# Relational graph layer: edge table built by one-hot matmuls instead of 160 scatters through memory

### Which function is being tuned?

```python
def reference(x, src, dst, edge_type_8, weight, root, bias, w_gate, b_gate):
    # x [1250, 1024] f32, 20000 edges, 8 relations; f32 throughout
    h = jnp.maximum(_layernorm(x, axis=-1), 0.0)
    u = h @ root + bias
    for r in range(8):
        mask = (edge_type_8 == r).astype(h.dtype)
        sums = segment_sum(h[src] * mask[:, None], dst, num_segments=n)
        cnt = segment_sum(mask, dst, num_segments=n)
        u = u + (sums / jnp.maximum(cnt, 1.0)[:, None]) @ weight[r]
    z = jnp.concatenate([u, h], axis=1) @ w_gate + b_gate
    return x + jnp.tanh(u) * z + h * (1.0 - z)
```

### What was edited?

The position of an edge is split into a low part (row of the table, 0 to 127) and a high part (column, 0 to 343). For each of the 160 columns c of the edge arrays, GpSimd makes a 125x128 matrix that holds the source at the low part, VectorE makes one that holds the target and a 125x344 one-hot of the high part, and TensorE multiplies the two by the one-hot and accumulates into PSUM banks 4 and 5: the two tables. Two such steps follow each k of the GEMM in slots 17 to 26 (NBUF = 4 buffers of each matrix). VectorE copies the tables out in slot 26. The scatters, the table in memory and its load are gone. The first group is summed from half slot 59 on instead of 67.

```diff
-    AGG_FROM, AGG_LAST = 2 * 33 + 1, 2 * slot(W_GH, 1) + 1
+    AGG_FROM, AGG_LAST = 2 * 29 + 1, 2 * slot(W_GH, 1) + 1
+    STEP0 = slot(1, 7)
+    STEP_TILE = EC // NJ
-    LOAD_AT = slot(3, 1)
+    NBUF = 4
...
+        lo_t = typ_f
+        rflat = reg[:, 4:6, :].rearrange("p b n -> p (b n)").bitcast(F16)
+        lo_src = rflat[:, 0:NBUF * P].rearrange("p (b n) -> p b n", b=NBUF)
+        lo_dst = rflat[:, NBUF * P:2 * NBUF * P].rearrange("p (b n) -> p b n", b=NBUF)
+        hi_hot = rflat[:, at:at + NBUF * TMAX].rearrange("p (b n) -> p b n", b=NBUF)
...  (sync)
-            def load_table():
-                for b in range(SQ):
-                    sp.wait_ge(s[f"scattered{b}"], 16 * EC // SQ)
-                sp.dma_start(table_i[:, :], table_rows.rearrange("(p t) one -> p (t one)", p=P)).then_inc(s["table_loaded"], 16)
...  (gpsimd)
-            pool.wait_ge(s["table_filled"], 16)
+            pool.wait_ge(s["pos_ready"], 1)
+            pool.wait_ge(s["lnT_lo"], len(LT))
+            def low_source(c, b):
+                pool.tensor_scalar(lo_src[0:EP, b, :], iota_t[0:EP, 0:P], lo_t[:, bass.ds(c, 1)],
+                                   src_f[:, bass.ds(c, 1)], ALU.is_equal, ALU.mult).then_inc(s["lo_src_ready"], 1)
             for c in range(EC):
-                if c % (EC // SQ) == 0:
-                    pool.wait_ge(s["pos_ready"], c // (EC // SQ) + 1)
-                pool.indirect_dma_start(out=table_rows, out_offset=bass.IndirectOffsetOnAxis(ap=at_i[:, c:c + 1], axis=0),
-                                        in_=packed[:, c:c + 1], in_offset=None).then_inc(s[f"scattered{c // (EC // SQ)}"], 16)
+                if c >= NBUF:
+                    pool.wait_ge(s["step_used"], c - NBUF + 1)
+                low_source(c, c % NBUF)
...  (vector)
-            def places(b):
...
+            def digits():
+                step(nc.vector.tensor_scalar(hi_t, pos, -(P - 1) / 2, 1.0 / P, ALU.add, ALU.mult))
+                step(nc.vector.tensor_scalar(hi_t, hi_t, ROUND, None, ALU.add))
+                step(nc.vector.tensor_scalar(hi_t, hi_t, -ROUND, None, ALU.add))
+                step(nc.vector.scalar_tensor_tensor(out=lo_t, in0=hi_t, scalar=-float(P), in1=pos, op0=ALU.mult, op1=ALU.add))
+                nc.vector.memset(inv[:, :], 0.0).then_inc(s["pos_ready"], 1)
+            def table_step(c):
+                b = c % NBUF
+                if c >= NBUF:
+                    dve.wait_ge(s["step_used"], c - NBUF + 1)
+                else:
+                    dve.wait_ge(s["lnT_lo"], len(LT))
+                nc.vector.tensor_scalar(lo_dst[0:EP, b, :], iota_t[0:EP, 0:P], lo_t[:, bass.ds(c, 1)],
+                                        dst1[:, bass.ds(c, 1)], ALU.is_equal, ALU.mult)
+                nc.vector.tensor_scalar(hi_hot[0:EP, b, :], iota_t[0:EP, :], hi_t[:, bass.ds(c, 1)], None,
+                                        ALU.is_equal).then_inc(s["step_ready"], 1)
             def table():
-                dve.wait_ge(s["table_loaded"], 16)
-                step(nc.vector.tensor_scalar(edge_src[:, :], table_i[:, :], 7, None, ALU.logical_shift_right))
-                step(nc.vector.tensor_scalar(table_i[:, :], table_i[:, :], P - 1, None, ALU.bitwise_and))
-                nc.vector.tensor_copy(edge_dst[:, :], table_i[:, :]).then_inc(s["table_ready"], 1)
+                dve.wait_ge(s["step_used"], EC)
+                nc.vector.tensor_copy(edge_dst[:, :], ps[:, 5, 0:TMAX])
+                step(nc.vector.tensor_scalar(iota_t[:, :], ps[:, 5, 0:TMAX], 0.0, 2.0 * P * 8, ALU.is_equal, ALU.mult))
+                nc.vector.tensor_tensor(edge_src[:, :], ps[:, 4, 0:TMAX], iota_t[:, :], ALU.add).then_inc(s["table_ready"], 1)
...  (vector, loop over slots t)
+                    if t >= STEP0 and t < STEP0 + NJ:
+                        for c in range((t - STEP0) * STEP_TILE, (t - STEP0 + 1) * STEP_TILE):
+                            table_step(c)
...
                     if REDUCE0 + 1 <= t <= REDUCE0 + SQ:
                         positions(t - REDUCE0 - 1)
-                        places(t - REDUCE0 - 1)
-                    if t == LOAD_AT:
+                    if t == REDUCE0 + SQ:
+                        digits()
+                    if t == STEP0 + NJ - 1:
                         table()
...  (tensor)
+            def table_step(c):
+                b = c % NBUF
+                if c == 0:
+                    pe.wait_ge(s["rank_used"], len(GCH))
+                pe.wait_ge(s["lo_src_ready"], c + 1)
+                pe.wait_ge(s["step_ready"], c + 1)
+                nc.tensor.matmul(ps[:, 4, 0:TMAX], lo_src[0:EP, b, :], hi_hot[0:EP, b, :], start=(c == 0),
+                                 stop=True, skip_group_check=True)
+                nc.tensor.matmul(ps[:, 5, 0:TMAX], lo_dst[0:EP, b, :], hi_hot[0:EP, b, :], start=(c == 0),
+                                 stop=True, skip_group_check=True).then_inc(s["step_used"], 1)
...  (tensor, loop over slots t and k, behind the six matmuls of k)
+                        if STEP0 <= t < STEP0 + NJ:
+                            for c in range(2):
+                                table_step((t - STEP0) * STEP_TILE + k * 2 + c)
```

More of the change, by code:

```diff
@@ L71, in gated_rgcn_preln @@
     REDUCE0 = slot(1, 2)
-    LOAD_AT = slot(3, 1)
+    NBUF = 4
     hs_rows = nc.dram_tensor("hs_rows", [N, D], F32).ap()
     y_rows = [nc.dram_tensor(f"y_rows{r}", [N, 2 * D], F16).ap() for r in range(R)]
-    table_rows = nc.dram_tensor("table_rows", [P * TMAX, 1], I32).ap()
     zh_rows = nc.dram_tensor("zh_rows", [N, D], F32).ap()
@@ L106, in gated_rgcn_preln @@
         edge_dst = sb("edge_dst", [P, TMAX], F32)
-        table_i = sb("table_i", [P, TMAX], I32)
         ident = sb("ident", [P, P], F32)
@@ L126, in gated_rgcn_preln @@
         ltile = sb("ltile", [NG, P], BF16)
-        placed = sb("placed", [P, SQ], F32)
         held = sb("held", [P, 2 * R], F32)
@@ L160, in gated_rgcn_preln @@
         src_f, dst_f, typ_f, grp, dst1, key, pos, hi_t = (ework[0:EP, b * EC:(b + 1) * EC] for b in range(8))
-        at_f = typ_f
-        at_i, packed, spare_i = (ints[0:EP, b, :] for b in range(3))
+        lo_t = typ_f
+        rflat = reg[:, 4:6, :].rearrange("p b n -> p (b n)").bitcast(F16)
+        lo_src = rflat[:, 0:NBUF * P].rearrange("p (b n) -> p b n", b=NBUF)
+        lo_dst = rflat[:, NBUF * P:2 * NBUF * P].rearrange("p (b n) -> p b n", b=NBUF)
+        at = 2 * NBUF * P
+        hi_hot = rflat[:, at:at + NBUF * TMAX].rearrange("p (b n) -> p b n", b=NBUF)
+        assert at + NBUF * TMAX <= 4 * D
         zslot = HOME[W_GH]
@@ L173, in gated_rgcn_preln @@
             "factors_ready", "scan_ready", "totals_done", "ltile_ready", "bounds_done", "bounds_ready",
-            "rank_done", "rank_used", "table_clear", "table_filled", "pos_ready", *(f"scattered{b}" for b in range(SQ)), "table_loaded", "table_ready",
+            "rank_done", "rank_used", "pos_ready", "lo_src_ready", "step_ready", "step_used", "table_ready",
             "gemm_done", "evac", "y_hi", "y_stored0", "y_stored1", "zh_stored0", "zh_stored1",
@@ L243, in _ @@
                         load_brow(bias)
[L244 to L247, removed]
                     if w in REL:
@@ L335, in _ @@
                 split_low(i)
-            pool.memset(table_i[:, :], 2 * 1024 * P).then_inc(s["table_clear"], 1)
-            pool.wait_ge(s["table_filled"], 16)
+            pool.wait_ge(s["pos_ready"], 1)
[3 more added lines that the diff above has]
+                                   src_f[:, bass.ds(c, 1)], ALU.is_equal, ALU.mult).then_inc(s["lo_src_ready"], 1)
             for c in range(EC):
-                if c % (EC // SQ) == 0:
-                    pool.wait_ge(s["pos_ready"], c // (EC // SQ) + 1)
-                pool.indirect_dma_start(out=table_rows, out_offset=bass.IndirectOffsetOnAxis(ap=at_i[:, c:c + 1], axis=0),
-                                        in_=packed[:, c:c + 1], in_offset=None).then_inc(s[f"scattered{c // (EC // SQ)}"], 16)
+                if c >= NBUF:
+                    pool.wait_ge(s["step_used"], c - NBUF + 1)
+                low_source(c, c % NBUF)
             for b in range(2):
@@ L871, in sum_group @@
                     pe.wait_ge(s["table_ready"], 1)
-                    pe.wait_ge(s["rank_used"], len(GCH))
                 sum_tile(t0, True)
```

### What does the profiler show before the change?

The page is one execution under the profiler, slowest core; times in us unless marked ns, Lnnn a source line. Parts: engine busy times, 40 slices in busy tenths (PEclk is TensorE's granted clock), DMA queues, the critical chain, the costliest instruction groups (busy, mean ns, idle before and its releaser), DMA issues.

```text
span 1604.2 us, 19995 instructions
## 1 busy us (share of the span) xinstructions
PE 1389.3 (87%) x6658; PEld 745.7 (46%) x6658; DVE 608.2 (38%) x866; ACT 345.8 (22%) x426; POOL 695.2 (43%) x1022
## 2 busy tenths in 40 slices
PE   1476999999990399799999999999999999897797
PEld 0233454466640145354545544545555455554464
DVE  5313976812300133123323323422422333454555
ACT  6324212212110111022122112203202211222221
POOL 2311000878777544445444544444544544410344
PEclk9877999999995599899999999999999999999899
DMA  5341032240030353633653464464465446411475
GB/s 189 121 165 50 40 122 90 54 129 2 1 119 1 110 157 117 208 119 125 184 190 114 135 239 138 135 241 139 124 226 163 131 149 221 137 48 58 130 201 163
DMA packets 68846, 207.96 MB, mean 130 GB/s; under 512 B 17862, under 2 KB 18493, under 8 KB 68763
## 3 DMA queue, kind: packets, MB, share of 16 engines
q0 software_dynamic: 33344, 82.22, 18.6%
q1 hardware_dynamic: 22746, 78.45, 14.5%
q10 hardware_dynamic: 12672, 46.14, 7.8%
HBM read 170.84 MB, written 56.58 MB: 142 GB/s over the span
## 4 chain that ended last, share of the span: by engine, by line
PE 65%; POOL 14%; issue 7%; DVE 6%; DMA 4%; ACT 3%; ACTq 0%; POOLq 0%; SPq 0%; DVEq 0%
PE ps L919 54%; POOL table_rows L344 12%; PE ps L859 9%; DMA reg<-y_rows,idx 3%; DVE W L591 1%; ACT reg L441 1%; DVE sd L549 1%; PE ps L891 1%; ACTq L414 0%; ACT W L420 0%; ACT reg L446 0%; DMA W<-in_x_dram 0%; DVE u L603 0%; DVE W L703 0%; DVE yhl L732 0%
## 5 line engine op out<-in xcount | busy, mean ns | idle before, releaser
L919 PE MATMUL ps<-W,hT 128*128 128x512 f16 (+2 forms) x5280 | 1177.4, 383 | 0.0
L919 PEld LDWEIGHTS ps<-W,hT 128*128 128x128 f16 (+2 forms) x5280 | 581.0, 111 | 551.1 <-issue 19.2
L364 POOL DMA_INDIRECT reg<-y_rows,idx x196 | 215.8, 1101 | 156.4 <-POOL idx L361 127.4
L344 POOL DMA_INDIRECT table_rows<-ints x160 | 194.9, 1218 | 201.7 <-issue 201.7
L859 PE MATMUL ps<-reg,onehot 128*125 x784 | 198.0, 394 | 92.1 <-POOL onehot L371 88.0
L509 ACT ACTIVATE yhl<-ps 128x1024 f16<-128x1024 f32 x80 | 81.9, 1024 | 889.9 <-PE ps L919 810.7
L677 DVE SCALAR_TENSOR_TENSOR yhl<-ps,yhl 128x1024 f16<-128x1024 f32 x80 | 97.9, 1223 | 455.7 <-ACT yhl L509 446.1
L859 PEld LDWEIGHTS ps<-reg,onehot 128*125 x784 | 101.0, 140 | 150.3 <-issue 100.4
L371 POOL TENSOR_SCALAR onehot<-iota_d,dcol 128x125 f16<-128x125 f16 x180 | 117.3, 651 | 106.3 <-DMA reg<-y_rows,idx 100.7
L360 POOL COPY dcol<-edge_dst 128x1 f32 x196 | 46.5, 237 | 183.9 <-PE ps L862 176.8
L430 ACT ACTIVATE W<-W,wsc 128x1024 f16<-128x1024 f32 x88 | 96.5, 1140 | 74.3 <-PE ps L919 61.7
(11 more groups left out here) (123 smaller groups left out, 528.6 us busy)
## 6 DMA issues: line engine op xcount, KB each, us to landing
y_rows<-yhl SPq DMA_DIRECT2D x72, 512.0 KB
W<-in_L_gnn_weight_dram ACTq DMA_DIRECT2D x64, 512.0 KB, 8.0
W<-in_L_gnn_w_gate_dram ACTq DMA_DIRECT2D x16, 512.0 KB, 9.8
reg<-in_x_dram SPq DMA_DIRECT2D x9, 512.0 KB, 4.3
hs_rows<-reg SPq DMA_DIRECT2D x9, 512.0 KB, 5.2
zh_rows<-reg SPq DMA_DIRECT2D x10, 448.0 KB
W<-zh_rows SPq DMA_DIRECT2D x10, 448.0 KB
W<-hs_rows SPq DMA_DIRECT2D x10, 448.0 KB
```

Of the source, the lines that this page charges most:

```text
L344: pool.indirect_dma_start(out=table_rows, out_offset=bass.IndirectOffsetOnAxis(ap=at_i[:, c:c + 1], axis=0), in_=packed[:, c:c + 1], in_of ...
L364: pool.indirect_dma_start(out=G[:, b, :], out_offset=None, in_=y_rows[rel], in_offset=bass.IndirectOffsetOnAxis(ap=idx[:, b, :], axis=0), ...
L919: last = nc.tensor.matmul(ps[0:rows, b + half, :], hT[:, v_h, k, n0:n0 + rows], Wh[:, HOME[w][k], v_w, half * HC:(half + 1) * HC], start=( ...
```

### How long did it take before?

| | us |
|---|---|
| median of 3 runs | 1604.4 (1600.03 to 1605.96) |
| profiled execution, own time | 1605.96 |
| its span, first to last instruction | 1604.2 |
| TensorE busy | 1389.3 (87%) |
| GpSimd busy | 695.2 (43%) |
| VectorE busy | 608.2 (38%) |
| ScalarE busy | 345.8 (22%) |

### Faster or slower?

The edit cost 1.1% of the run time.

The changed kernel took 1620.3 us (median of 4 runs, 1617.5 to 1622.1) against 1602.2 us for the kernel before in the same rounds: a ratio of 1.011, 95% interval 1.0093 to 1.0129. It is 1.1% slower. The profiled execution took 1619.02 us, its span is 1617.3 us.

A forecast was written before the change was run, and what follows sets the result against it. TensorE was taken to bound the kernel around the change, but for one 68.3 us hole. 1604 - 68 + 46 + 28 + 4 = 1614 us, with easier later waits 1612 us; range 1590 to 1638.

The forecast's parts named there:

- its three outcomes: Kernel time against the kernel before: faster by over 0.5% (chance 0.24), within 0.5% (0.33), slower (0.43).
- The 68 us taken away: TensorE's wait until 545 us for the first one-hot tile, behind 160 scatters on GpSimd, should be gone as a whole.
- The 46 us of added matmuls: 320 matmuls of 344 columns added to TensorE's order, 0.143 us each: 46 us more.
- The 28 us of waits: TensorE waiting for VectorE at the steps: about 11 us at slot 17 and 17 us at later tiles.
- 11 forecast: Slot 17: TensorE waits about 11 us for VectorE, busy until about 314 us with reduce, digits and two weight halves.
- 17 forecast in nine: Each later tile's first step waits for VectorE: about 1 us six times and 3.6 us three times.
- 0.65 was forecast: GpSimd needs near 0.65 us a step, less than TensorE's 0.95 us per step.
- three of 3.6 us: In three later tiles the first step waits for the eviction (1.22 us) and two weight halves (2.47 us).
- the six of 1 us: In six later tiles the first step waits about 1 us for VectorE's eviction, behind ScalarE's copy.
- The 4 us for operations that come late: 4 us added because VectorE and GpSimd had not worked side by side at this rate before.
- The microsecond or two from easier waits later: Later waits for one-hot tiles may ease by a microsecond or two, as the groups are spread wider: 1614 to 1612 us.
- the forecast 78: Price of the slots with steps: 46 us of matmuls, 28 us of waits and 4 us for late operations.

### Why was the prediction right in the main, and where it was off?

The prediction was 1612 us, 8 more than before; 1620.3 us was measured, 18 more. Its direction and its range held; of its three outcomes a slower kernel was the likeliest, at 0.43. The main cause of the outcome: the ten slots that hold the new steps became 83.6 us longer, while the filled hole and the waits for gathers behind it gave back 71 in the profiled executions (13 us difference there, 18 in the medians). Of the 83.6 us, 47 are the added matmuls, 26 are waits at the new steps, and most of the rest is TensorE at half its clock behind the long ones.

**The 68 us taken away: right in size, and only half explained.** The wait of 68.3 us is gone from TensorE's waits. But it was put down to the scatters alone. In the kernel before, moving TensorE's first group behind the scatters, and nothing else, gave 1607.2 us: TensorE then waited 60.5 us for an eviction, because VectorE stood 76.6 us at the table's copy in its own order. With the table's load (SyncE) and that copy moved too the kernel took 1558.7 us, scatters and all. So the hole was made by where the first group and the table stand in the program's order. SyncE held the same hole: ScalarE waited 64.7 us for a store that stands behind the load; which of load and copy counted was not separated. The change gets rid of all of these waits, since its table is ready in time. The Trainium skill ("PSUM — Partial Sum Buffer", section "Engine vs sequencer instructions") says that the queues of ScalarE, VectorE and GpSimd are strictly first in, first out; the trace agrees, with an eviction that was ready to run behind a 76.6 us wait.

**The 46 us of added matmuls: right.** Six GEMM matmuls that took 1.30 us take 1.89 with four step matmuls between them, 0.147 us each, 47 us in all. With the steps and the first group two slots later and VectorE four steps ahead (1577.3 us) the delay at the end of the steps was 54.1 us, so the matmuls are nearly all that is left.

**The 28 us of waits: right as a sum, in part by luck.** 26.0 us were measured: 10.8 at the first step (11 forecast), 0.2 at the second, and 15.0 in six waits for VectorE (17 forecast in nine). The first step was charged to VectorE, and VectorE was ready at 313.2 us; but what ended the wait, at 313.4 us, was GpSimd's first operation, which took 2.88 us where 0.65 was forecast. Of the nine later waits, three of 3.6 us came with 3.4, 3.4 and 2.6; of the six of 1 us two came, three (slots 21 to 23) left no wait to be seen, and one was 3.5 us. That one, slot 24, the forecast had not seen, and it stands in for the three that did not come. VectorE there waits for ScalarE's sums of the next weights before it can make the weight maximum, and the new steps stand behind that: 11.2 us more than before in that slot, against 5.1 us in each of slots 21 to 23. Putting VectorE's first four steps ahead of the eviction removed all of the 15.0 us and took the kernel from 1620.3 to 1596.1 us, so these waits are shown as a cause. GpSimd's steps were priced at 0.65 us and took 0.91 on average; this is still less than TensorE's 0.94 us per step, so it cost nothing beyond the first.

**The 4 us for operations that come late: too small a term, for another reason.** 83.6 - 47 - 26 leaves about 11 us. Behind the four longest waits (10.8, 3.4, 3.4 and 3.5 us) the first six GEMM matmuls took 2.53 to 2.56 us instead of 1.30, and the step matmuls 0.29 to 0.47 us instead of 0.15; the granted clock was 0.50 and 0.51 behind the first two. Behind the other waits for VectorE (2.6, 1.0 and 1.0 us) the six took 1.30. A wait was priced at its length; each of the four long ones cost 1.5 to 3 us more, about 8 us in all (an estimate, from how much longer these slots were than where the waits were gone). Taking 15.0 us of waits away gave 24 us, which agrees. The last 3 us were not traced.

**The microsecond or two from easier waits later: right as a net, but not harmless.** Hole and later waits together gave back 71 us in the profiled executions, 70 were forecast. Yet the prediction took the start of the first group, four tiles earlier than before, as something that costs nothing. With the steps left alone and the first group two slots later than in the changed kernel, 1606.8 us were measured, 13.6 less. The waits for one-hots were 8.9 us instead of 17.0, and TensorE's busy time for the same work in the stretch behind the steps was 835 instead of 840 us. So the place of the groups against the gathers is worth 13.6 us, three quarters of the 18 us by which the changed kernel is slower. Which transfer meets which group was not taken apart further, and what the best place is stays open.

In the profiled executions the difference was 13 us against 8 forecast, and the last 5 are the slots with steps, which cost 83.6 us instead of the forecast 78. The medians differ by 18; the profiled execution before, at 1605.96 us, was the slowest of its four.

### What carries over to other kernels?

Before a wait is put down to the work that ends it, look for every engine that stands in its own order at the result; here two constants (where the first group is summed, and where the table is loaded and copied), moved together, gave 45 us (2.9%) with the slow scatters left as they were, and the change that replaced the scatters by matmuls cost 18. Work that was added to the engine that bounds the kernel was paid in full here (47 us), and its operands have to be made some steps ahead of everything else that the producing engine does at a tile's end: four steps ahead gave 24 us. Price a long wait of TensorE with the half-speed microseconds behind it.

### What did the runs show of the hardware that was not expected?

GpSimd's step (one 125x128 one-hot matrix) ran at 0.78 us where VectorE was idle and far slower beside VectorE's weight halves, the operations that split the next GEMM's weights into two f16 parts (L587). The timeline of the kernel after (start, us, engine, line, operation; x is the count):

```profile
310.30 1.28 DVE L587 SCALAR_TENSOR_TENSOR W<-W,wsc 128x1024 f16<-128x1024 f32 x1
310.49 7.24 POOL L335 TENSOR_SCALAR reg<-iota_t,ework 125x128 f16<-125x128 f16 x6 [175.49 <-DVE inv L649]
311.49 1.28 DVE L587 SCALAR_TENSOR_TENSOR W<-W,wsc 128x1024 f16<-128x1024 f32 x1
313.46 0.45 PE L861 MATMUL ps<-reg 125*128 125x344 f16 x1 [10.84 <-POOL reg L335]
...
329.33 1.56 POOL L335 TENSOR_SCALAR reg<-iota_t,ework 125x128 f16<-125x128 f16 x2 [0.32 <-PE ps L863]
```

The first step began at 310.49 and released TensorE at 313.46, nearly 3 us for an operation that takes 0.78 us at 329.33. VectorE ran two operations that read two SBUF tensors until 312.8 us. The Trainium skill ("SBUF — State Buffer", section "Who interferes with whom") names one pair of SBUF ports that VectorE and GpSimd share under an exclusive lock; this trace agrees with it. That it is not merely the cost of a first execution is shown by the changed kernel with its steps two slots later: there GpSimd's first and third operations began beside weight halves and took 2.81 and 2.78 us, the second and the fourth did not and took 0.78 and 0.79. It cost little in the changed kernel: VectorE's own first step was ready only at about 313.2 us.
